# Folding every slot on TensorE, early maxima and row scaling on VectorE, in an adjacency kernel

## What was changed

Every slot of the first 15 groups is folded on TensorE and counted from the fold; ScalarE's own counts of the fourth slots, their results and the code that adds them up at the end are gone. A slot is given back once it is folded and transposed. VectorE takes the maximum of chunks 3 and 5, the second and third odd chunk of the run, instead of GpSimd. The scaling of the finished rows (subtract the mean, multiply by the reciprocal deviation) moves from two GpSimd instructions of 128x512 to four VectorE instructions of 128x128 each; GpSimd keeps the power that gives the deviation.

```diff
+FIRST_CUTS = (3, 5)
+    SCALE_AT = CHUNKS // 4
-    by_fold = [not (n % WIDES == WIDES - 1) for n in range(COUNTS)]
...
         def wait_slot(engine, n):
             done = n - A_RING + 1
-            if done <= COUNTS and by_fold[done - 1]:
-                engine.wait_ge(folded, fold_index[done])
-            elif done <= COUNTS:
-                engine.wait_ge(s_counted, 2 * (done - fold_index[done]))
+            if done <= COUNTS:
+                engine.wait_ge(folded, done)
...
# VectorE
+            def scale(g):
+                dve.wait_ge(norm_step, g + 1)
+                if g >= 1:
+                    dve.wait_ge(o_stored, 16 * g)
+                scale_tiles(slice(0, TILES))
+            def scale_tiles(tiles):
+                for t in range(tiles.start, tiles.stop):
+                    ins = V.tensor_scalar(o_sb[:, t * D:(t + 1) * D], y_sb[:, t * D:(t + 1) * D], mean[:, t:t + 1],
+                                          rstd[:, t:t + 1], ALU.subtract, ALU.mult)
+                ins.then_inc(o_ready, 1)
             for k in range(ALL):
                 g, c = divmod(k, CHUNKS)
                 if on_vector[k]:
                     square(k)
+                if k + 1 in FIRST_CUTS:
+                    a = a_chunk(k + 1)
+                    V.tensor_scalar(a, a, 0.0, None, ALU.max).then_inc(cut_first, 1)
+                if c == SCALE_AT and g >= 2:
+                    scale(g - 2)
...
# ScalarE
             def square(k):
-                act.wait_ge(cut_ready, squares_of_kind(k))
+                if k in FIRST_CUTS:
+                    act.wait_ge(cut_first, FIRST_CUTS.index(k) + 1)
+                else:
+                    act.wait_ge(cut_ready, squares_of_kind(k) - len(FIRST_CUTS))
...
-            def count_turned(k):
-                at = 2 * (k // 2 - fold_index[k // 2]) + k % 2
-                act.wait_ge(turned, k + 1)
-                S.activation(a_chunk(k), a_chunk(k), ACT.Sign, accum_out=s_count[:, at:at + 1]).then_inc(s_counted, 1)
...
-                    if not by_fold[k // 2 - 1]:
-                        count_turned(k - 2)
                     square(k)
                     filter(k - 1)
-                    if not by_fold[k // 2]:
-                        count_turned(k - 1)
-                if k % 2 == 1 and 3 <= k <= LAST + 1 and by_fold[(k - 3) // 2]:
+                if k % 2 == 1 and 3 <= k <= LAST + 1:
                     count_folded((k - 3) // 2)
...
# TensorE
-                if k % 2 == 1 and 1 < k < LAST and by_fold[k // 2]:
+                if k % 2 == 1 and 1 < k < LAST:
                     fold_slot(k // 2)
...
# GpSimd
-            def normalise(g):
...
+            def power(g):
+                pool.wait_ge(mv_ready, g + 1)
                 if g >= 1:
                     pool.wait_ge(o_ready, g)
-                    pool.wait_ge(o_stored, 16 * g)
-                pool.wait_ge(mv_ready, g + 1)
-                G.tensor_tensor(o, y, mean[:, :].unsqueeze(2).broadcast_to([D, TILES, D]), ALU.subtract)\
-                    .then_inc(norm_step, 1)
                 G.tensor_tensor(rstd[:, :], var_eps[:, :], minus_half[:, :], ALU.pow).then_inc(norm_step, 1)
-                G.tensor_tensor(o, o, rstd[:, :].unsqueeze(2).broadcast_to([D, TILES, D]), ALU.mult).then_inc(o_ready, 1)
...
-                    if not on_vector[2 * n - 3]:
+                    if not on_vector[2 * n - 3] and 2 * n - 3 not in FIRST_CUTS:
                         cut(2 * n - 3)
...
-                    normalise(g - 2)
+                    power(g - 2)
```

More of the change, by code:

```diff
@@ L91, in build @@
         f_count = sb("f_count", [D, COUNTS])
[L92 to L95, removed]
+        bound = sb("bound", [D, 2 + GROUPS - 1])
+        bound_max = sb("bound_max", [D, 1])
+        bound_all = sb("bound_all", [1, 1])
         over_i = sb("over_i", [1, 1], I32)
@@ L134, in build @@
         cut_ready = sem("cut_ready")
+        cut_first = sem("cut_first")
         squared_v = sem("squared_v")
@@ L141, in build @@
         folded = sem("folded")
-        s_counted = sem("s_counted")
-        counts_clear = sem("counts_clear")
         f_counted = sem("f_counted")
@@ L217, in build @@
         EXACT_STEPS = 2 + 6 * STEP_BITS + 11
[L218 to L221, removed]
+        thr_i = sb("thr_i", [D, 1], I32)
+        cand_i = sb("cand_i", [D, 1], I32)
+        bit_i = sb("bit_i", [D, 1], I32)
+        ok_i = sb("ok_i", [D, 1], I32)
+        cnt = sb("cnt", [D, 1])
+        need = sb("need", [D, 1])
         def exact_rows(dve, V, moments):
@@ L374, in _ @@
             V.memset(t_tiles[:, T_RING - 1, 0:GROUP // 2], 0.0).then_inc(warm_set, 1)
-            V.memset(f_count[:, :], 0.0).then_inc(counts_clear, 1)
             dve.sem_inc(y_ready, 2)
+            def scale(g):
[8 more added lines that the diff above has]
+                ins.then_inc(o_ready, 1)
             for k in range(ALL):
@@ L397, in _ @@
             finish(GROUPS - 2)
+            scale(GROUPS - 2)
             STEPS = (TILES + 4) * (GROUPS - 1)
@@ L411, in scale_half @@
             def scale_half(half):
[L412 to L416, removed]
+                dve.wait_ge(norm_step, GROUPS + half)
+                scale_tiles(slice(2 * half, 2 * half + 2))
             dve.wait_ge(x_loaded, 16 * GROUPS)
@@ L420, in _ @@
             dve.wait_ge(mv_ready, GROUPS - 1)
-            dve.wait_ge(bound_mm, 3)
+            dve.wait_ge(bound_mm, 2)
             V.tensor_reduce(bound[:, 0:2], work[:, 4, 0:CHUNKS * 2].rearrange("p (c t) -> p t c", t=2),
                             AX.X, ALU.add).then_inc(bound_step, 1)
-            V.tensor_reduce(bound[:, 2:GROUPS + 1], work[:, 4, D:D + COUNTS].rearrange("p (g c) -> p g c", c=WIDES),
+            V.tensor_reduce(bound[:, 2:], work[:, 4, D:D + COUNTS].rearrange("p (g c) -> p g c", c=WIDES),
@@ L425, in _ @@
                             AX.X, ALU.add).then_inc(bound_step, 1)
[L426 to L430, removed]
-            dve.wait_ge(bound_step, 4)
@@ L432, in _ @@
[L432 to L443, removed]
+            dve.wait_ge(bound_step, 2)
+            V.tensor_reduce(bound_max[:, :], bound[:, :], AX.X, ALU.max).then_inc(bound_step, 1)
+            add_half(0)
+            dve.wait_ge(bound_turned, 1)
@@ L444, in _ @@
+            V.tensor_reduce(bound_all[:, :], work[0:1, 0, 0:D], AX.X, ALU.max).then_inc(bound_step, 1)
+            dve.wait_ge(bound_step, 4)
+            V.tensor_scalar(over_i[:, :], bound_all[:, :], TOP + 0.5, None, ALU.is_gt).then_inc(flag_ready, 1)
             add_half(1)
@@ L477, in count_last_group @@
                                  accum_out=a_count[:, c, part:part + 1]).then_inc(a_counted, 1)
-            def count_turned(k):
-                at = 2 * (k // 2 - fold_index[k // 2]) + k % 2
-                act.wait_ge(turned, k + 1)
-                S.activation(a_chunk(k), a_chunk(k), ACT.Sign, accum_out=s_count[:, at:at + 1]).then_inc(s_counted, 1)
             def count_folded(n):
-                act.wait_ge(folded, fold_index[n] + 1)
-                sums = work[:, fold_index[n] % 4, :]
+                act.wait_ge(folded, n + 1)
+                sums = work[:, n % 4, :]
                 S.activation(sums, sums, ACT.Sign, accum_out=f_count[:, n:n + 1]).then_inc(f_counted, 1)
@@ L531, in _ @@
             act.wait_ge(consts_loaded, 32)
-            act.wait_ge(counts_clear, 1)
             for k in range(ALL):
@@ L540, in _ @@
                         count_last_group(k)
-                    if k == LAST + 1 and not by_fold[COUNTS - 1]:
-                        count_turned(LAST - 1)
                     filter(k - 1)
@@ L632, in fold_slot @@
                 wait_squared(pe, 2 * n + 1)
-                pe.wait_ge(f_counted, fold_index[n] + 1)
+                pe.wait_ge(f_counted, n + 1)
                 upper = a_tiles[:, n % A_RING, :, :].bitcast(BF16).rearrange("p i (n two) -> p i n two", two=2)
@@ L636, in fold_slot @@
                     w = i % 4
-                    ins = T.matmul(work[32 * w:32 * w + 32, fold_index[n] % 4, :], fold_bf[:, :], upper[:, i, :, 1],
+                    ins = T.matmul(work[32 * w:32 * w + 32, n % 4, :], fold_bf[:, :], upper[:, i, :, 1],
                                    start=(i < 4), stop=(i >= STRIPS - 4))
@@ L713, in _ @@
             multiply_half(ALL - 1, 0, 0, BLOCKS)
-            pe.wait_ge(f_counted, 4 + fold_index[COUNTS])
-            pe.wait_ge(s_counted, 2 * (COUNTS - fold_index[COUNTS]))
+            pe.wait_ge(f_counted, 4 + COUNTS)
             pe.wait_ge(a_counted, 2 * CHUNKS)
@@ L720, in _ @@
             T.matmul(work[:, 4, D:D + COUNTS], same_fold_sb, f_count[:, :], start=True, stop=True).then_inc(bound_mm, 1)
-            T.matmul(work[:, 4, 2 * D:2 * D + BY_ACT], same_row_sb, s_count[:, :], start=True, stop=True)\
-                .then_inc(bound_mm, 1)
             multiply_half(ALL - 1, 1, 0, BLOCKS // 2)
             turn_back_half(0)
-            pe.wait_ge(bound_step, 7)
-            for t in range(3):
```

(18 more changed lines are left out.)

## What the kernel has to compute

```python
sim = tanh(adj * adj)
filt = sim * (adj > 0)
vals, idx = top_k(filt, 350)                 # per row; only rows with over 350 entries lose any
new_adj = scatter of the kept values
h2 = tanh(x @ W_proj + b_proj)
feat = relu(new_adj @ (h2 @ W_gcn) + b_gcn)
out = layernorm(x + feat)                    # over the 128 features, no affine part
```

## Where the time went without the edit

| | before |
|---|---|
| median of 3 executions | 1051.21 us (1049.22 to 1052.67) |
| profiled execution | 1049.51 us, span 1047.7 us |
| PE (TensorE) busy | 989.8 us, 94% |
| DVE (VectorE) busy | 889.5 us, 85% |
| ACT (ScalarE) busy | 876.9 us, 84% |
| POOL (GpSimd) busy, with issuing loads | 881.4 us, 84% |
| chain that ended last, by engine | PE 55%, DVE 21%, issue 12%, POOL 6%, ACT 3%, DMA 2% |

### Its profile

How to read it: one execution, slowest core, us unless ns; L and a number is a source line. 1 busy time by engine, 2 the same in 40 slices (tenths; PEclk the granted TensorE clock), 3 DMA queues, 4 the chain that set the end, 5 groups by cost and what they waited for, 6 DMA issues and landing times.

```text
span 1047.7 us, 8930 instructions
## 1 busy us (share of the span) xinstructions
PE 989.8 (94%) x3203; PEld 465.0 (44%) x3203; DVE 889.5 (85%) x413; ACT 876.9 (84%) x437; POOL 881.4 (84%) x1137
## 2 busy tenths in 40 slices
PE   9997999999999899999999899999999999999697
PEld 6643344434434343443434344343434434344486
DVE  0889797998979799897979989797998979899684
ACT  6778798797879879797987979788797988879894
POOL 6496997979799797989979798997979889794811
PEclk9999899999999999999999999999999999999999
DMA  9976996979799697988979698896969889795811
GB/s 316 342 258 227 314 323 226 323 236 321 247 305 314 226 323 234 321 268 296 313 230 320 221 334 275 281 319 228 321 227 326 287 270 320 231 322 184 281 44 33
DMA packets 167726, 282.55 MB, mean 270 GB/s; under 512 B 83072, under 2 KB 100096, under 8 KB 167680
## 3 DMA queue, kind: packets, MB, share of 16 engines
q0 software_dynamic: 147456, 269.03, 76.8%
q1 hardware_dynamic: 19648, 12.73, 4.1%
q10 hardware_dynamic: 576, 0.20, 0.1%
HBM read 277.17 MB, written 4.19 MB: 269 GB/s over the span
## 4 chain that ended last, share of the span: by engine, by line
PE 55%; DVE 21%; issue 12%; POOL 6%; ACT 3%; DMA 2%; SPq 0%; POOLq 0%; DVEq 0%
PE acc L652 48%; DVE t_tiles L371 11%; DVE a_tiles L364 8%; POOL a_tiles L784 4%; PE work L637 3%; DMA a_tiles<-in_adj 2%; PE acc L676 2%; PE work L676 2%; POOL a_tiles L774 1%; ACT t_tiles L494 1%; ACT junk L476 1%; ACT a_tiles L467 1%; DVE stats L344 1%; DMA g_sb<-in_x 1%; DVE y_sb L339 0%
## 5 line engine op out<-in xcount | busy, mean ns | idle before, releaser
L652 PE MATMUL acc<-t_tiles,g_sb 128*128 128x512 f32 x1920 | 838.4, 596 | 4.2 <-ACT t_tiles L494 4.2
L784 POOL DMA_DIRECT2D a_tiles<-in_adj x1024 | 607.9, 602 | 102.2 <-ACT a_tiles L483 93.7
L371 DVE STREAM_TRANSPOSE t_tiles<-a_tiles 128x4096 f32<-128x4096 f32 x128 | 561.4, 4422 | 34.9 <-ACT a_tiles L467 34.8
L652 PEld LDWEIGHTS acc<-t_tiles,g_sb 128*128 128x128 f32 x1920 | 361.5, 190 | 463.5 <-issue 456.9
L494 ACT ACTIVATE t_tiles<-t_tiles 128x4096 f32<-128x4096 f32 x128 | 462.5, 3613 | 113.6 <-DVE t_tiles L371 113.6
L364 DVE SCALAR_TENSOR_TENSOR a_tiles<-a_tiles 128x4096 f32<-128x4096 f32 x67 | 295.2, 4406 | 107.5 <-DMA a_tiles<-in_adj 107.3
L774 POOL TENSOR_SCALAR a_tiles<-a_tiles 128x4096 f32<-128x4096 f32 x61 | 220.4, 3613 | 32.8 <-DVE a_tiles L364 31.7
L467 ACT ACTIVATE a_tiles<-a_tiles 128x4096 f32<-128x4096 f32 x61 | 220.0, 3606 | 30.4 <-POOL a_tiles L774 30.3
L483 ACT ACTIVATE a_tiles<-a_tiles 128x4096 f32<-128x4096 f32 x30 | 108.1, 3604 | 0.0
L637 PE MATMUL work<-a_tiles,fold_bf 128*32 128x512 bf16 x720 | 49.9, 396 | 35.2 <-issue 35.2
L637 PEld LDWEIGHTS work<-a_tiles,fold_bf 128*32 128x32 bf16 x720 | 15.7, 95 | 72.4 <-issue 61.3
(11 more groups left out here) (74 smaller groups left out, 196.6 us busy)
## 6 DMA issues: line engine op xcount, KB each, us to landing
a_tiles<-in_adj POOLq DMA_DIRECT2D x1024, 256.0 KB, 5.5
x_sb<-in_x SPq DMA_DIRECT2D x16, 256.0 KB, 8.3
out_dram<-o_sb SPq DMA_DIRECT2D x15, 256.0 KB, 4.8
g_sb<-in_x SPq DMA_DIRECT2D x3, 1024.0 KB, 10.6
g_sb<-in_x SPq DMA_DIRECT2D x4, 256.0 KB, 3.9
out_dram<-o_sb SPq DMA_DIRECT2D x2, 128.0 KB, 2.0
eye_sb<-in_eye ACTq DMA_DIRECT2D x1, 64.0 KB, 3.4
junk<-in_L_gnn_W_proj ACTq DMA_DIRECT2D x1, 64.0 KB, 3.8
```

The source lines that it names most:

```text
L371: V.transpose(t_tiles[:, k % T_RING, :].rearrange("p (b i r) -> p i b r", i=STRIPS, r=32), a_chunk(k).rearrange("p i (b r) -> p i b r", r= ...
L652: ins = T.matmul(acc[:, g % 2, :], g_sb[:, c, b, :], t_tiles[:, k % T_RING, b * GROUP:(b + 1) * GROUP], start=(c == 0 and b == 0), stop=(c ...
L784: pool.dma_start(dst, src).then_inc(a_loaded[n % A_RING], 16)
```

## On the chip

The kernel now needs 2.3% less time.

| | before | after |
|---|---|---|
| median of 4 executions | 1050.22 us (1047.63 to 1052.67) | 1026.33 us (1025.49 to 1026.58) |
| ratio | 1 | 0.9771, 95% interval 0.9746 to 0.9797 |
| span of the profiled execution | 1047.7 us | 1023.6 us |
| PE busy | 989.8 us | 1004.3 us |
| PE idle (span less busy) | 57.9 us | 19.3 us |

The change is faster by 24 us. TensorE has 14.5 us more to do and 38.6 us less idle time; the difference is the 24.1 us between the spans.

A forecast was written before the change was run, and what follows sets the result against it. TensorE was taken to set the pace: 35.2 us of fold waits less 15 us of new folds would be 20 us; taking most of it, 18 us less, gave 1033 us, range 1023 to 1048 us.

The forecast's parts named there:

- TensorE sets the pace, and its waits at the fold are the gain: Middle groups: the chain of waits runs through TensorE's products; its fold waits, 35.2 us over the run, would mostly go.
- Why it waited: At the fold: ScalarE's count directly precedes the awaited square; without it the square ends about 3.6 us earlier, exceeding the 2.15 us wait.
- GpSimd's wait of 93.7 us for the counts: At GpSimd's loads of the next slot: counts hold them 93.7 us in all; with the change slots come back earlier.
- The price of the folds: On TensorE's path: the change adds 15 folds of 1.02 us, or 15 us.
- The two maxima at the start: VectorE near the start: at most 4.4 us each, delaying first transposes about as much as loads come forward; counted as nothing.
- The scaling on VectorE: VectorE, per group: scalings of 512 columns, an estimated 0.6 us, against 107 us of idle time ahead of its squares.
- The way to a slower time: Squares still come late through several engines in order, waits stay, folds come on top: 1066 us; chance of slower 0.11.

## Afterwards

### Why the forecast of 1033 us was right in size, and which of its steps were wrong

The main cause of the measured outcome: in every fourth slot of the kernel before, ScalarE's own counts held the slot, so GpSimd's next loads started late, and TensorE in the end waited at its folds, 35.2 us in all. With the slot counted by a fold these waits are 0.0 us. What shows it: with ScalarE kept as busy as before, but its counting operations moved to another tile and the slot given back after the transposes, the kernel took 1012.5 us where the kernel before took 1052.7 in the same comparison, and of the waits at the fold only one was left, 8.1 us near the start.

**TensorE sets the pace, and its waits at the fold are the gain.** Right. The forecast took most of 35.2 us of waits; all of them went, and TensorE's waits in the last group fell from 9.8 to 2.9 us besides, which the sum had left out. TensorE's idle time fell by 38.6 us altogether. In the middle groups TensorE has no gap after the change.

**Why it waited.** Wrong. The forecast reasoned that a count of 3.6 us stands directly ahead of the square on ScalarE, so taking it out ends the square 3.6 us earlier. It named GpSimd's wait of 93.7 us for the counts too, but as a second effect. It was the first: freeing the slot, with ScalarE as busy as ever, brought 40 us; leaving out ScalarE's operations as well brought another 13 us (to 999.6 us). With the slot free, an operation of the same length stood directly ahead of the square just as the count had, and TensorE came to that fold 2.35 us after the square had ended. What was directly ahead of the late instruction in the timeline was not what had made the round of slots late. Whether freeing ScalarE's time with the slot still held would also have ended the waits was not run.

**TensorE's clock.** Not in the forecast. In the trace of the kernel before, TensorE stood idle from 99.4 to 107.1 us, and its granted clock was 0.50, the lower of its two levels, from 103 to 111 us; in the middle groups of that trace it was 1.00. The executions timed beside the experiments had more of the lower level: the kernel before was granted 0.980 to 0.984 on average, the kernel with the slot freed 0.990 to 0.994. By an estimate from spans and mean clocks, (1 - 0.982) x 1051 less (1 - 0.992) x 1011, up to 11 of the 40 us came by way of the clock. For the traces before and after the change, at 0.990 and 0.994, the same estimate gives 4 us. No run separates this part from the waits.

**The price of the folds.** 15 folds of 1.02 us, 15 us. Under-sized: folds for these slots against no counting at all cost 18.7 us (1018.4 less 999.6 us), 1.25 us each. The folds' own busy time grew by 16.5 us, and that of the same products by 5.4 us.

**The two maxima at the start.** They took 2.28 and 2.29 us, under the bound of 4.4 us, and nothing measured speaks against counting nothing for them: with the scaling on GpSimd, and the maxima on VectorE or on GpSimd too, the kernel took 1020.8 and 1018.4 us, with overlapping intervals.

**The scaling on VectorE.** Wrong by a factor of nearly ten. The forecast put it at 0.6 us a group and left it off the path, as VectorE had idle time. In the changed kernel the four scalings took 5.79 us in a group of 60 us, because one of the four stands until GpSimd's maximum of a chunk has ended; the other three take 0.34 to 0.44 us each. This fills VectorE to 59.86 of 60 us. TensorE still has no gap in the middle, but VectorE no longer runs ahead of it, and in the last group TensorE loses time. Against the kernel with the folds of all slots but scaling and maxima left on GpSimd, the changed kernel's TensorE is 0.9 us later at the transposes that open the last group (917.28 and 916.34 us), 3.3 us later at those inside it (977.50 and 974.25 us), and 6.1 us later at the end of the span; its waits for ScalarE in the last group's products are 2.9 us, and 0.0 without the moves. With the scalings moved behind the transposes, at a time without a maximum, the four took 1.09 us, the kernel took 1020.3 us and VectorE was at 55.7 of 60 us. Putting scaling and maxima back on GpSimd gave 1018.4 us.

The Trainium skill, page "SBUF — State Buffer", section "Who interferes with whom", says that VectorE and GpSimd share a pair of ports under an exclusive lock, which a VectorE instruction with two inputs in SBUF contends for just as `tensor_scalar` in its two-port mode does, and that the one that comes second stands until the other has ended. The traces agree in that both forms stood beside a maximum, up to 5.0 and 5.1 us, ending within 0.2 us of it. Which of the two came first they don't show so clearly: in 13 of 14 groups of the changed kernel the scaling that stood has a recorded start 1.2 to 1.3 us ahead of the maximum's; why, no run here shows.

**The way to a slower time.** The waits staying with the folds on top, 1066 us, did not happen. A slower kernel lay in the other half of the change: the moves from GpSimd to VectorE alone, with the counts kept, took 1062.2 us, 1% more than before.

Put together, by medians: the slot freed early, 1052.7 to 1012.5 us; ScalarE's time freed, to 999.6; the folds that do the counting, to 1018.4; scaling and maxima moved to VectorE, to 1026.3. The forecast of 1033 us was near partly by luck. It put the scaling at nothing on the path, and the kernel that was in fact free of that cost, with all slots folded and scaling and maxima left on GpSimd, took 1018.4 us, below the forecast's range of 1023 to 1048 us: 34 us of gain where 18 were forecast. What was missing on that side (the last group's waits, and a part that came by the clock) was larger than the missing price of the folds, and the 8 us of the scaling, which the forecast hadn't counted either, brought the time back towards it.

### What to carry to other kernels

When a ring of buffers is refilled late, look for who gives the buffer back last, not only for what stands ahead of the late instruction: the wait of the engine that issues the loads (here 93.7 us on GpSimd, off the critical chain) named the cause. Work moved from one engine to another is to be priced beside what its neighbour does at that moment: the same instruction cost 0.34 us or 5.0 us by its place in the order. And an engine that has lost its lead over the bottleneck can look harmless in the steady part: here VectorE without a lead left TensorE 0.9 us behind at the opening of the last group and 6.1 us behind at its end.

### What the runs showed of the hardware

- VectorE's scaling of 128x128 float32 takes 0.34 us, and up to 5.0 us when GpSimd's maximum over 128x4096 runs beside it; beside GpSimd's issuing of loads four of them took 1.09 us.
- GpSimd's small work is longer beside some VectorE work too: its power on 128x4 elements took 1.88 us when it began while VectorE squared a chunk (it ended 0.9 us after the square), and 1.03 us while VectorE transposed. The batch of 16 loads that GpSimd issued across VectorE's two maxima took 12.43 us, and 11.06 and 13.31 us in two other kernels with these maxima on VectorE; the next batch took 9.41 us.
- The maximum of 128x4096 float32 takes 2.28 us on VectorE and 3.61 us on GpSimd.
